# Two chained 3x3 convolutions with group norm: layer 1 takes its two bands on the two halves of the partitions, and shared rows are copied on chip by GpSimd

## The chip, the cores and the metric

The kernel runs on one core of one Trainium2 chip. The time is device microseconds of one execution, and the time before is the median of three runs. The profile is of one further execution of the same program, and its own time stands beside the median in the table below.

## What is computed

Eight images of 8 channels with 1024x1024 float32 values go through two layers. Each layer normalises the channels in four groups of two over the whole image, convolves with a 3x3 kernel and adds the result to its input:

```python
    def _gn(v, G=4, eps=1e-5):
        ...
        m = jnp.mean(g, axis=(2, 3, 4), keepdims=True)
        s = jnp.var(g, axis=(2, 3, 4), keepdims=True)
        return ((g - m) / jnp.sqrt(s + eps)).reshape(v.shape)
    ...
    x = x + _L0_conv_ref(_gn(x), L0_conv_weight, L0_conv_bias)
    x = x + _L1_conv_ref(_gn(x), L1_conv_weight, L1_conv_bias)
```

The mean and variance of a layer's whole input must be known before its first row is convolved. The scale, the mean and the residual are folded into the weights and the bias, so that a convolution is nothing but matrix products.

## The kernel before

The work is done in **windows**: one layer of one pair of images. `WINDOWS` holds eight: layer 0 of pairs 0 and 1, layer 1 of pair 0, layer 0 of pair 2, layer 1 of pair 1, layer 0 of pair 3, layer 1 of pairs 2 and 3. I number them 0 to 7; windows 2, 4, 6 and 7 are layer 1. Ahead of window 0 there is a stretch of some 200 us in which the statistics of pair 0 are read from `x`. The statistics of the later pairs are read during windows 0 to 4 (`load_stat` on SyncE, `take_x` on VectorE): one 1 MB tile per unit in window 0, one for every two units in windows 1 to 4, none in windows 5 to 7.

A window has 86 **units** of work (`STEPS`): 85 of 12 output rows and a last one of four. A unit has two **bands** of six output rows, and a band needs eight input rows: its own six and one more at each end. The contraction runs over 64 partitions, eight rows times eight channels, and gives 64 partitions of output, of which 48 are used. So four small products (two images, two bands) stand side by side in the 128x128 array, and a unit is 24 matrix products of 512 columns in the program, which the trace shows as 48 instructions at L574.

In the tile `x_tile`, which has a ring of four slots (`RING`), an image lies on one half of the partitions and the two bands lie one behind the other in the free dimension. Both layers do so. Layer 1 gets its input from `mid_dram`, which layer 0 has written as rows of (row, channel). Since adjacent bands share two rows, every unit loads 16 rows of both images for 12 rows of output.

In a step of the window's loop, for unit `u`, the engines do this, each in its own queue (`in_order` writes five units out, loops over 15 times four, and writes 21 out):

- TensorE (`convolve`) waits for the eviction of unit `u-2`, whose PSUM half it takes over, and for the load of unit `u`, and then convolves.
- ScalarE (`evict`, then `load`) waits for the convolution of `u`, evicts image 0, and issues the loads of unit `u+4` into the slot that `u` has left. In layer 1 the eviction is two operations of 64 partitions, one for each band.
- VectorE (`evict` in layer 1, at L657) evicts image 1 in the same way. In layer 0 it takes statistics of the result instead (`take_mid`, L633). In the windows with statistics, every other unit has the four operations of `take_x` ahead of this.
- GpSimd (`wait_for_result`, `store`) waits for the evictions of `u` and issues the two stores. At the ends of windows it also writes the zero-padding columns (`write_pads`, L369).

Near the end of a window (units 69 to 81) the constants of the next one are made: aggregates of statistics, two small products, a root, the weights and the bias (`prepare`).

Of the kernel before, what the change touches and what calls it, by code (L numbers as in the profile page):

```python
# [6 lines left out]
ALU = mybir.AluOpType  # L7
ACT = mybir.ActivationFunctionType
AX_X = mybir.AxisListType.X

P = 128
# [14 lines left out]

ROWS_IN = 8
# [7 lines left out]
LAST_ROWS = SIDE - LAST_ROW  # L35
LAST_IN = SIDE - ROWS_IN
# [17 lines left out]
COLS0 = VALID + CH * ROWS_IN + VALID  # L54
COLS1 = VALID + CH * ROWS_OUT + VALID
INNER, TOP, BOTTOM = range(3)

# [41 lines left out]
class Unit:  # L99


    def __init__(self, win, b, k=0):
        self.win, self.b, self.k = win, b, k
        self.last = b == LAST
        self.n = k * RING + b
        self.bank = b % 2
# [50 lines left out]
def rows_of_kind(kind):  # L157

    first = {INNER: 1, TOP: 0, BOTTOM: ROWS_IN - LAST_ROWS}[kind]
    return first, min(ROWS_OUT, ROWS_IN - first)  # L160


def conv_preact_blocks(nc: bass.Bass, x: bass.AP, taps: bass.AP, bias_in: bass.AP,
# [5 lines left out]
    with ExitStack() as ctx:  # L169
# [10 lines left out]
        band0 = sb("band0", [P, KW, COLS0])  # L180
        ident0 = sb("ident0", [P, COLS0])
        band1 = sb("band1", [P, 3, KW, COLS1])
        ident1 = sb("ident1", [P, 3, COLS1])
        by_row = sb("by_row", [P, KW, HALF])
# [3 lines left out]
        own_group = sb("own_group", [P, 2, BOTH])  # L188
        mid_group = sb("mid_group", [P, 2, GROUPS])
        average = sb("average", [P, P])  # L190
        wts0 = sb("wts0", [P, 2, KW, COLS0])
        wts1 = sb("wts1", [P, 2, 3, KW, COLS1])
        bias = sb("bias", [P, 2, 3, 2])
# [6 lines left out]
        mv_mid = sb("mv_mid", [P, 2, 2, 2])  # L200
        share = sb("share", [P, 2, BOTH])
        mean = sb("mean", [P, BOTH])
        shift = sb("shift", [P, 2, BOTH])
# [4 lines left out]
        picked = sb("picked", [P, 2, BOTH])  # L208
        own_mean = sb("own_mean", [P, 1])
        own_rstd = sb("own_rstd", [P, 1])  # L210
        taken = sb("taken", [P, 1])
# [3 lines left out]
        SETUP = 16 * (4 * ROWS_IN + 2)  # L215
        bands_zeroed = sem("bands_zeroed")
        constants = sem("constants")
        CONSTANTS = 9
# [4 lines left out]
        stat_used = sem("stat_used")  # L223
        unit_begun, results_seen = sem("unit_begun"), sem("results_seen")
# [12 lines left out]
        def row_in(unit, band=0):  # L237

            if unit.last:
                return LAST_IN  # L240
            if isinstance(unit.n, int):
                return max(UNIT_ROWS * unit.n + ROWS_OUT * band - 1, 0)
            return unit.n * UNIT_ROWS + (ROWS_OUT * band - 1)
# [44 lines left out]
        def _(pool):  # L288
            pool.memset(ident0[:, :], 0.0)
            pool.memset(ident1[:, :, :], 0.0)  # L290
            pool.memset(own_group[:, :, :], 0.0)
# [83 lines left out]
            for win in WINDOWS:  # L375
                def step(unit, in_loop):
# [3 lines left out]
                    if following is not None and following.b < RING and not in_loop \  # L380
                            and following.win is not win:
                        if following.b == 0:
                            pool.wait_ge(pad_known, following.win.w + 1)
# [515 lines left out]
```

## Time and profile before

| What | Value |
|---|---|
| Median of three runs | 4434.4 us (4412.5 to 4435.24) |
| The profiled execution | 4430.1 us |
| Its span, first to last instruction | 4428.1 us |
| TensorE busy | 3760.2 us (85%) |
| VectorE busy | 2458.7 us (56%) |
| ScalarE busy | 1500.4 us (34%) |
| GpSimd busy | 713.8 us (16%) |
| Moved by DMA | 1524.67 MB, mean 344 GB/s |
| Chain that ended last | TensorE 50%, DMA 42%, VectorE 4%, the rest 4% |

The chain of waits is followed back from the last instruction, at each step to what released it. The share of 42% for DMA is therefore time in which the next convolution waited for nothing but a load. Transfers of one queue overlap, so a long landing time can be a queue and not a slow transfer. The DMA share of a stretch adds up packets, which include their own waiting, so 1.0 does not prove that no more could be moved; the rate in GB/s beside it says more.

### The profile page before, as it was taken

What the parts mean: (1) busy time and instruction counts of PE and PEld (TensorE: products, weight loads), DVE (VectorE), ACT (ScalarE), POOL (GpSimd) and SP (SyncE); (2) the same over time, 40 slices, a digit from 0 to 9 for tenths busy, and PEclk for the clock granted to TensorE, in tenths of its full rate; (3) what the DMA queues carried; (4) which work ended last, traced back from release to release, by engine and by line L of the source; (5) the groups of instructions that cost most, each with busy time, mean ns of one, the idle gap of its engine ahead of it and who ended that gap; (6) DMA issues with size and microseconds to landing.
All of it is one profiled execution on the core that took longest, in us unless ns stands there. A gap on an engine that the chain in (4) does not pass through costs nothing.

```text
span 4428.1 us, 88413 instructions
## 1 busy us (share of the span) xinstructions
PE 3760.2 (85%) x33328; PEld 1523.8 (34%) x33328; DVE 2458.7 (56%) x3384; ACT 1500.4 (34%) x1389; POOL 713.8 (16%) x1441
## 2 busy tenths in 40 slices
PE   0187778988899888898889977899999999999998
PEld 0032223433333333343333323334444334344343
DVE  7866666555565555555556555564445544554444
ACT  0032223433333333333333333334443344434443
POOL 0011111111111111111111111112121111111121
PEclk9999999999999999999999999999999999999999
DMA  9899999999999999999999999999999999999998
GB/s 348 341 361 376 371 368 351 333 375 374 374 354 323 329 333 330 328 334 375 376 375 342 322 329 336 338 331 327 355 359 344 320 331 342 332 331 329 339 343 295
DMA packets 388575, 1524.67 MB, mean 344 GB/s; under 512 B 49376, under 2 KB 49504, under 8 KB 355680
## 3 DMA queue, kind: packets, MB, share of 16 engines
q10 hardware_dynamic: 198368, 717.45, 52.2%
q0 software_dynamic: 153216, 536.96, 31.7%
q1 hardware_dynamic: 36864, 268.45, 16.4%
q8 instruction: 94, 1.54, 0.1%
q14 instruction: 33, 0.27, 0.0%
HBM read 985.80 MB, written 536.87 MB: 344 GB/s over the span
## 4 chain that ended last, share of the span: by engine, by line
PE 50%; DMA 42%; DVE 4%; issue 2%; ACTq 2%; ACT 1%; DVEq 0%; POOL 0%; POOLq 0%; SPq 0%
PE conv L574 50%; DMA x_tile<-mid_dram 22%; DMA x_tile<-x_dram 18%; DVE bn_x L623 2%; DMA stat_tile<-x_dram 1%; ACTq L446 1%; ACTq L465 1%; DVE bn_mid L633 1%; ACT out_tile L428 0%; ACT out_tile L436 0%; DVE out_tile L657 0%; DVEq L623 0%; DVE mv_x L662 0%; DVE mv_mid L668 0%; DVE bn_mid L786 0%
## 5 line engine op out<-in xcount | busy, mean ns | idle before, releaser
L574 PE MATMUL conv<-x_tile,wts 64*64 64x512 f32 x32832 | 3740.8, 606 | 455.1 <-issue 218.5
L574 PEld LDWEIGHTS conv<-x_tile,wts 64*64 64x64 f32 x32832 | 1501.7, 136 | 2675.2 <-issue 2623.5
L657 DVE TENSOR_SCALAR out_tile<-conv,bias 64x1024 f32<-64x1024 f32 x684 | 878.0, 1284 | 998.3 <-PE conv L574 992.8
L633 DVE BATCH_NORM_STATS2 bn_mid<-out_tile 128x512 f32 (+1 forms) x1376 | 850.0, 680 | 925.5 <-ACT out_tile L428 890.9
L436 ACT ACTIVATE out_tile<-conv,bias 64x1024 f32<-64x1024 f32 x684 | 759.5, 1110 | 1324.2 <-PE conv L574 1319.9
L428 ACT ACTIVATE out_tile<-conv,bias 128x1024 f32<-128x1024 f32 x680 | 720.6, 1111 | 1369.2 <-PE conv L574 1369.2
L623 DVE BATCH_NORM_STATS2 bn_x<-stat_tile 128x512 f32 (+1 forms) x1024 | 630.4, 679 | 29.1 <-DMA stat_tile<-x_dram 26.3
L349 POOL DMA_DIRECT2D mid_dram<-out_tile x688 | 346.9, 506 | 1779.6 <-ACT out_tile L428 1658.3
L361 POOL DMA_DIRECT2D out_dram<-out_tile x680 | 348.4, 514 | 1718.7 <-DVE out_tile L657 1632.5
L504 PE MATMUL conv<-share,average 128*128 128x8 f32 x24 | 4.2, 271 | 201.2 <-DVE share L676 201.2
L504 PEld LDWEIGHTS conv<-share,average 128*128 128x128 f32 x24 | 3.5, 199 | 206.9 <-issue 206.9
L477 ACT ACTIVATE root<-var 128x8 f32<-128x8 f32 x8 | 1.7, 208 | 167.5 <-DVE var L720 167.4
L668 DVE BATCH_NORM_AGGREGATE mv_mid<-bn_mid 128x2 f32<-128x1020 f32 (+1 forms) x16 | 39.5, 2471 | 0.1
L369 POOL COPY x_tile<-pad 128x4 f32<-128x4 f32 x32 | 6.3, 202 | 164.2 <-DVE pad L747 164.2
L662 DVE BATCH_NORM_AGGREGATE mv_x<-bn_x 128x2 f32<-128x192 f32 x32 | 29.9, 985 | 0.3
L549 PEld LDWEIGHTS conv<-taken,band 64*64 64x64 f32 x384 | 16.5, 144 | 6.4 <-issue 3.9
L549 PE MATMUL conv<-taken,band 64*64 64x1 f32 x384 | 16.3, 201 | 2.3 <-DVE taken L745 2.3
L422 ACT ACTIVATE out_tile<-conv,bias 64x1024 f32<-64x1024 f32 x8 | 8.9, 1109 | 24.8 <-PE conv L574 24.7
L477 ACT ACT_TABLE_LOAD x1 | 1.3, 1283 | 34.8 <-issue 34.8
L356 POOL DMA_DIRECT2D out_dram<-out_tile x16 | 7.8, 495 | 10.3 <-DVE out_tile L657 10.3
L424 ACT ACTIVATE out_tile<-conv,bias 64x1024 f32<-64x1024 f32 x8 | 8.9, 1109 | 0.1
L553 PE MATMUL conv<-bias_col,ident 64*64 64x1 f32 x64 | 8.0, 193 | 0.0
(54 smaller groups left out, 66.7 us busy)
## 6 DMA issues: line engine op xcount, KB each, us to landing
x_tile<-x_dram ACTq DMA_DIRECT2D x680, 512.0 KB, 11.9
x_tile<-mid_dram ACTq DMA_DIRECT2D x680, 512.0 KB, 12.9
stat_tile<-x_dram SPq DMA_DIRECT2D x256, 1024.0 KB, 10.0
mid_dram<-out_tile POOLq DMA_DIRECT2D x680, 384.0 KB, 8.9
out_dram<-out_tile POOLq DMA_DIRECT2D x680, 384.0 KB, 9.3
x_tile<-x_dram ACTq DMA_DIRECT2D x8, 256.0 KB
x_tile<-mid_dram ACTq DMA_DIRECT2D x8, 256.0 KB
mid_dram<-out_tile POOLq DMA_DIRECT2D x8, 128.0 KB, 6.2
```

Source lines behind the costliest of these rows:

```text
L349: pool.dma_start(mid[win.image + i, bass.ds(unit.n * OUT_ROWS, rows), :], out_tile[VALID:VALID + rows, slot, i]) \
L361: pool.dma_start(pair[:, bass.ds(unit.n * UNIT_ROWS + band * ROWS_OUT, ROWS_OUT), :], out_tile[VALID:VALID + OUT_ROWS, slot, band]) \
L428: last = act.activation(out_tile[0:parts, slot, i], conv[0:parts, bank, i], ACT.Identity, bias=bias[0:parts, win.parity, edge, i:i + 1])
L436: last = act.activation(out_tile[0:HALF, slot, band], conv[half, bank, 0], ACT.Identity, bias=bias[half, win.parity, kind, 0:1])
L446: act.dma_start(x_tile[:, slot, band, 1:SIDE + 1], rows.rearrange("n c r w -> (n c) r w")) \
L465: act.dma_start(x_tile[half, slot, :, 1:SIDE + 1], both) \
L549: last = nc.tensor.matmul(to, band1[half, kind, kw, own] if layer else band0[half, kw, own], taken[half, :], start=(kw == 0), stop=(not la ...
L574: last = nc.tensor.matmul(conv[HALF * band:HALF * (band + 1), bank, i, c:c + BANK], weights(unit, i, band, kw), x_tile[HALF * i:HALF * (i ...
L623: last = dve.bn_stats(bn_x[:, bass.ds(t * STAT_PARTS + q, 1), :].rearrange("p a b -> p (a b)"), stat_tile[:, s, q * BANK:(q + 1) * BANK])
L633: last = dve.bn_stats(bn_mid[0:parts, unit.win.pair % 2, i, bass.ds(unit.n * 2 + h, 1), :] .rearrange("p a b -> p (a b)"), out_tile[0:part ...
L657: last = dve.tensor_scalar(out_tile[HALF:P, slot, band], conv[half, bank, 1], bias[half, win.parity, kind, 1:2], None, ALU.add)
L668: return dve.bn_aggr(mv_mid[:, region, i, :], bn_mid[:, of.pair % 2, i, first:end, :] .rearrange("p a b -> p (a b)"))
```

## The change

**Layer 1** keeps a band on each half of the partitions: `x_tile[0:64]` has the first band of both images (one behind the other in the free dimension), `x_tile[64:128]` has the second. The rows lie in an order (`PLACES`) that puts each pair of shared rows on 16 partitions that start at a multiple of 32.

**Loads of layer 1** bring 12 rows of both images, each row once: 80 partitions and 16 partitions, in two transfers. The four shared rows of a unit are not loaded. `copy_first_halo` copies the first band's upper two rows from the unit before (16 partitions, two images of 1024 columns), and `copy_second_halo` copies the second band's upper two rows from the first band of the same unit. Both are `tensor_copy` on GpSimd, and GpSimd issues them for unit `u+2` in step `u`, behind the stores of unit `u`. The first unit of a window loads its upper edge separately (`edge_loaded`).

**New waits.** TensorE waits for `first_halo` and `second_halo` of a unit. GpSimd waits for the loads of units `u+1` and `u+2`. ScalarE waits for `first_halo` of unit `u+1` before it loads over unit `u`.

**Evictions of layer 1** become one operation of 128 partitions for ScalarE (first band) and one for VectorE (second band), where each had two of 64.

**Layer 0** computes rows 12n+1 to 12n+12 in unit n, where it computed 12n to 12n+11, so that a unit of layer 1 finds its 12 rows in one run; unit 0 stores one row more. Its loads stay at 16 rows. The order of rows within `mid_dram` is changed through the columns of the weights (`BLOCKS0`). Statistics of `mid` have three regions where they had two, and the weights of layer 1 are made for each image.

```diff
             def store(unit):
...
+            def copy_first_halo(unit):
+
+                earlier = unit.before(1)
+                pool.wait_ge(x_loaded[earlier.slot], (earlier.turn + 1) * 32)
+                pool.sem_inc(results_seen)
+                pool.wait_ge(pads_written, pads[0])
+                pool.tensor_copy(x_tile[0:PAIR, unit.slot, :, 1:SIDE + 1],
+                                 x_tile[HALF:HALF + PAIR, earlier.slot, :, 1:SIDE + 1]) \
+                    .then_inc(first_halo, 1)
...
+            def copy_second_halo(unit):
+
+                pool.wait_ge(x_loaded[unit.slot], (unit.turn + 1) * 32)
+                pool.sem_inc(results_seen)
+                pool.wait_ge(pads_written, pads[0])
+                pool.tensor_copy(x_tile[HALF + HALF // 2:HALF + HALF // 2 + PAIR, unit.slot, :,
+                                        1:SIDE + 1],
+                                 x_tile[HALF // 2:HALF // 2 + PAIR, unit.slot, :, 1:SIDE + 1]) \
+                    .then_inc(second_halo, 1)
...
                 def step(unit, in_loop):
                     wait_for_result(unit)
                     store(unit)
...
+                    following = unit.after(2)
+                    if following is not None and following.win.layer == 1 and following.b:
+                        copy_first_halo(following)
+                    if following is not None and following.win.layer == 1 and not following.last:
+                        copy_second_halo(following)
...
             def evict(unit):
...
-                for band in range(1 if unit.last else BANDS):
-                    half = slice(HALF * band, HALF * (band + 1))
-                    kind = edge if band == 0 else INNER
-                    last = act.activation(out_tile[0:HALF, slot, band], conv[half, bank, 0],
-                                          ACT.Identity, bias=bias[half, win.parity, kind, 0:1])
+                else:
+                    last = act.activation(out_tile[:, slot, 0], conv[:, bank, 0], ACT.Identity,
+                                          bias=bias1[:, win.parity, unit.kind:unit.kind + 1])
                 last.then_inc(evicted_a, 1)
...
             def load(unit):
...
-                        act.dma_start(x_tile[half, slot, :, 1:SIDE + 1], both) \
-                          .then_inc(x_loaded[slot], 16)
+                def load_rows(part, first, rows, done):
+                    both = mid[win.image:win.image + 2, bass.ds(first, rows), :]
+                    act.dma_start(x_tile[part:part + rows, slot, :, 1:SIDE + 1],
+                                  both.rearrange("n r w -> r n w")).then_inc(done, 16)
...
+                if unit.kind == TOP:
+                    load_rows(CH, 0, CH, edge_loaded)
+                load_rows(VALID, first, MID_PARTS, x_loaded[slot])
+                load_rows(P - PAIR, first + MID_PARTS, PAIR, x_loaded[slot])
...
+                        neighbour = unit.after(1)
+                        if win.layer == 1 and neighbour is not None and neighbour.win is win:
+                            act.wait_ge(first_halo, halos_through(neighbour))
                         load(following)
...
             def convolve(unit, read=None):
                 win, slot, bank = unit.win, unit.slot, unit.bank
                 pe.wait_ge(x_loaded[slot], (unit.turn + 1) * 32)
+                if win.layer == 1:
+                    if unit.kind == TOP:
+                        pe.wait_ge(edge_loaded, 16 * (same_layer_before(win) + 1))
+                    else:
+                        pe.wait_ge(first_halo, halos_through(unit))
+                    if not unit.last:
+                        pe.wait_ge(second_halo, halos_through(unit) + 1)
...
-                    last = dve.tensor_scalar(out_tile[HALF:P, slot, band], conv[half, bank, 1],
-                                             bias[half, win.parity, kind, 1:2], None, ALU.add)
-                last.then_inc(evicted_v, 1)
+                dve.tensor_scalar(out_tile[:, slot, 1], conv[:, bank, 1],
+                                  bias1[:, win.parity, INNER:INNER + 1], None, ALU.add) \
+                    .then_inc(evicted_v, 1)
```

GpSimd in the loop of a layer 1 window, one step. Before, the step is a wait for both evictions and two stores (an `ISA` row here prepares the address of the DMA behind it):

```order
L338 REGISTER_ALU
L341 REGISTER_ALU [waits evicted_a]
L361 ISA [waits evicted_v]
L361 DMA out_dram<-out_tile 16x6x1024
L361 ISA
L361 DMA out_dram<-out_tile 16x6x1024
```

Now the two copies for the unit after next stand behind the stores, and each waits for a load:

```order
L354 REGISTER_ALU
L357 REGISTER_ALU [waits evicted_a]
L387 ISA [waits evicted_v]
L387 DMA out_dram<-out_tile 16x6x1024
L387 ISA
L387 DMA out_dram<-out_tile 16x6x1024
L407 COPY x_tile<-x_tile 16x2x1024 [waits x_loaded0,pads_written]
L418 COPY x_tile<-x_tile 16x2x1024 [waits x_loaded1,pads_written]
```

The copies moved in behind the wait for the evictions of the step's own unit; nothing of them stands ahead of it.

ScalarE in the same loop, one step. Before, two evictions and two loads of 64 partitions:

```order
L407 REGISTER_ALU
L436 ACTIVATE out_tile<-conv,bias 64x1024 [waits stored1,conv_done]
L436 ACTIVATE out_tile<-conv,bias 64x1024
L465 ISA
L465 DMA x_tile<-mid_dram 64x2x1024
L465 ISA
L465 DMA x_tile<-mid_dram 64x2x1024
```

Now one eviction, a wait for the copy that reads the slot's old rows, and the two smaller loads:

```order
L471 REGISTER_ALU
L488 ACTIVATE out_tile<-conv,bias 128x1024 [waits stored1,conv_done]
L550 REGISTER_ALU
L510 ISA [waits first_halo]
L510 DMA x_tile<-mid_dram 80x2x1024
L510 ISA
L510 DMA x_tile<-mid_dram 16x2x1024
```

One eviction is gone, and `first_halo` now stands ahead of the loads.

## Rows read from the trace of the kernel before

**Rows 1.** The page's head: busy time of each engine.

```profile
span 4428.1 us, 88413 instructions
PE 3760.2 (85%) x33328; PEld 1523.8 (34%) x33328; DVE 2458.7 (56%) x3384; ACT 1500.4 (34%) x1389; POOL 713.8 (16%) x1441
```

**Rows 2.** Stretches, windows 2, 4, 6, 7: busy (instructions), granted clock, DMA share, GB/s.

```profile
core 0: us, PE busy (x) PEld busy (x) DVE busy (x) ACT busy (x) POOL busy (x), PEclk, DMA share, GB/s
...
1355.80:1934.74 578.94, 489.84 (x4152) 191.48 (x4144) 310.20 (x332) 190.06 (x172) 89.85 (x178) 0.94 1.01 328
...
2461.26:3028.96 567.70, 479.93 (x4152) 187.62 (x4144) 310.23 (x332) 190.08 (x172) 89.84 (x178) 0.95 1.01 330
...
3484.32:3957.53 473.21, 454.96 (x4180) 188.02 (x4176) 234.86 (x210) 190.07 (x172) 89.84 (x178) 1.00 1.01 332
3957.53:4419.75 462.22, 443.82 (x4052) 190.77 (x4044) 218.20 (x171) 188.75 (x171) 87.08 (x170) 1.00 1.00 331
```

**Rows 3.** Stretches: the 60 looped units of window 2, then of window 1.

```profile
1389.00:1817.00 428.00, 346.25 (x2857) 130.71 (x2853) 225.98 (x239) 131.02 (x119) 61.61 (x120) 0.92 1.01 333
...
865.00:1243.00 378.00, 330.72 (x2884) 131.12 (x2880) 219.50 (x360) 127.07 (x121) 60.65 (x120) 0.96 1.02 374
```

**Rows 4.** Chain of waits in window 4: start, us, what.

```profile
2775.46 20.42 DMA x_tile<-mid_dram
2795.89 0.14 issue
2796.02 5.42 PE conv L574 x48
2801.50 0.05 issue
```

**Rows 5.** Timeline, window 7's loop: start, us, instruction, count [idle before].

```profile
4192.92 2.58 DVE L657 TENSOR_SCALAR out_tile<-conv,bias 64x1024 f32<-64x1024 f32 x2 [2.57 <-PE conv L574]
...
4193.16 1.37 ACTq L465 DMA_DIRECT2D x_tile<-mid_dram  x2
...
4196.29 1.15 POOL L361 DMA_DIRECT2D out_dram<-out_tile  x2 [4.01 <-DVE out_tile L657]
...
4198.07 1.11 ACT L436 ACTIVATE out_tile<-conv,bias 64x1024 f32<-64x1024 f32 x1 [2.92 <-PE conv L574]
```

**Rows 6.** The page's groups: the longest operation of VectorE ahead of an eviction.

```profile
L668 DVE BATCH_NORM_AGGREGATE mv_mid<-bn_mid 128x2 f32<-128x1020 f32 (+1 forms) x16 | 39.5, 2471 | 0.1
```

**Rows 7.** GpSimd's groups by form: count | busy us, mean ns | idle before.

```profile
L369 POOL COPY x_tile<-pad 128x4 f32<-128x4 f32 x32 | 6.3, 202 | 164.2 <-DVE pad L747 164.2
...
L297 POOL TENSOR_SCALAR_AFFINE_SELECT ident<-one 64x64 f32<-64x64 f32 x2 | 0.6, 290 | 0.1
...
L290 POOL MEMSET ident<- 128x240 f32 x1 | 0.3, 302 | 0.0
...
L313 POOL TENSOR_SCALAR_AFFINE_SELECT own_group<-own_group 128x8 f32<-128x8 f32 x1 | 0.2, 198 | 0.1
...
L291 POOL MEMSET own_group<- 128x16 f32 x1 | 0.1, 111 | 0.0
```

**Rows 8.** GpSimd's timeline at the start and at the end of window 5.

```profile
1.95 0.78 POOL L303 TENSOR_SCALAR_AFFINE_SELECT ident<-one 64x48 f32<-64x48 f32 x3
2.80 0.29 POOL L297 TENSOR_SCALAR_AFFINE_SELECT ident<-one 64x64 f32<-64x64 f32 x1
...
3466.36 1.00 POOL L349 DMA_DIRECT2D mid_dram<-out_tile  x2 [4.15 <-ACT out_tile L428]
3467.35 0.20 POOL L369 COPY x_tile<-pad 128x4 f32<-128x4 f32 x1
```

**Rows 9.** Timeline of TensorE in window 2, behind a long and a short wait.

```profile
1505.78 13.09 PE L574 MATMUL conv<-x_tile,wts 64*64 64x512 f32 x96 [4.61 <-issue]
...
1534.47 5.81 PE L574 MATMUL conv<-x_tile,wts 64*64 64x512 f32 x52 [1.04 <-issue]
```

**Rows 10.** The page's DMA issues: KB each, us to landing.

```profile
x_tile<-mid_dram ACTq DMA_DIRECT2D x680, 512.0 KB, 12.9
```

More of the change, by code:

```diff
@@ new lines, in _ @@
+                for row in range(1, ROWS_OUT + 1):
+                    alone(pool.affine_select(
+                        ident1[half, VALID + row - 1:VALID + CH * ROWS_OUT:ROWS_OUT],
+                        one[half, 0:CH], [[-1, CH]], ALU.is_equal, 0.0, -PLACES[i][row], 1))
+            alone(pool.affine_select(own_group[:, 0, 0], one[:, 0:BOTH], [[-2 * ROWS_IN, BOTH]],
+                                     ALU.is_ge, 0.0, 0, 1))
+            alone(pool.affine_select(own_group[:, 0, 0], own_group[:, 0, 0], [[2 * ROWS_IN, BOTH]],
+                                     ALU.is_ge, 0.0, 2 * ROWS_IN - 1, -1))
@@ new lines, in _ @@
+            for region, steps, start, end, first, below in (
+                    (0, UNITS, 0, P, VALID, VALID + OUT_ROWS),
+                    (1, 1, 0, HALF // 2, PAIR, 2 * PAIR),
+                    (1, 1, HALF // 2, HALF, PAIR, PAIR + CH),
+                    (2, 1, 0, HALF // 2, CH, 2 * CH)):
+                part = mid_group[start:end, region]
+                alone(pool.tensor_scalar(part, same_group[start:end, 0:CH:GROUP_CH],
+                                         float(ROWS * GROUP_CH * P * steps * SIDE / GROUP_SIZE),
+                                         0.0, ALU.mult, ALU.add))
+                alone(pool.affine_select(part, part, [[0, GROUPS]], ALU.is_ge, 0.0, -first, 1))
+                alone(pool.affine_select(part, part, [[0, GROUPS]], ALU.is_ge, 0.0, below - 1, -1))
@@ L415, in evict @@
                         act.wait_ge(mid_taken, earlier.layer_count + 1)
-                edge = BOTTOM if unit.last else TOP if isinstance(unit.n, int) and unit.n == 0 \
-                    else INNER
                 if win.layer == 0:
@@ L516, in var_sum @@
                 last.then_inc(var_summed, 1)
-            def columns(layer, kind, i, band):
-                if layer:
-                    first = VALID * i
-                elif band:
-                    first = VALID + CH
-                else:
-                    first = {INNER: CH, TOP: 0, BOTTOM: 4 * CH}[kind]
-                return slice(first, first + HALF)
-            def weights(unit, i, band, kw):
-                win = unit.win
-                half = slice(HALF * i, HALF * (i + 1))
-                top = isinstance(unit.n, int) and unit.n == 0 and band == 0
-                kind = BOTTOM if unit.last else TOP if top else INNER
-                own = columns(win.layer, kind, i, band)
-                if win.layer == 0:
-                    return wts0[half, win.parity, kw, own]
-                return wts1[half, win.parity, kind, kw, own]
@@ L677, in mean_shares @@
                     return
-                for region in range(2):
+                for region in range(3):
                     for i in range(2):
@@ L699, in var_shares @@
                     return
-                for region in range(2):
+                for region in range(3):
                     for i in range(2):
```

377 lines of the change are left out of this document (197 added, 180 removed).

## The prediction

> **What bounds the kernel now.** I read the page's head first, then the stretches by window, then the chain of waits, then the timeline of one step. The head [rows 1] makes TensorE the busiest engine at 85%, and GpSimd at 16% looks idle. That share is an average over stages, so the windows decide. Each stretch of [rows 2] reaches from the first eviction of a layer 1 window to the first of the next, 86 units (85 in window 7, which ends with its last eviction). That gives 578.94/86 = 6.73 us a unit in window 2, 6.60 in window 4, 5.50 in window 6 and 5.44 in window 7, together 2082 us. The other 2348 us of the profiled 4430.1 are layer 0 and the start, which the change leaves as they are but for details.
>
> Windows 2 and 4 are bound by loads. Their looped units take 428/60 = 7.13 us at 333 GB/s [rows 3], and in the chain [rows 4] a load of 20.42 us stands ahead of a convolution of 5.42 us. The bytes agree: a unit loads 1.049 MB, stores 0.786 and reads 0.524 of statistics, 2.359 MB, which at 333 GB/s is 7.08 us. Window 1 moves the same bytes at 374 GB/s in 378/60 = 6.30 us, so 333 is what this stage's transfers reach and no limit of the chip. Windows 6 and 7 have no statistics: 1.835 MB at 333 is 5.51 us, against 5.15 us between two evictions where TensorE never waits (4192.92 to 4198.07) [rows 5]. There both limits are close.
>
> So the bytes that the change saves, four of 16 loaded rows or 0.262 MB a unit, are worth up to 0.8 us a unit in windows 2 and 4, and at most 0.35 us in windows 6 and 7, where TensorE takes over.
>
> **What the change removes.** Loads fall to 0.786 MB a unit. The limit by bytes becomes 2.097/333 = 6.30 us in the looped units with statistics, and 4.7 us without. ScalarE's and VectorE's evictions become one operation each. By [rows 5] two of VectorE's take 2.58 us, one then 1.29. TensorE does the same products on the same four quarters of the array, so 5.15 us stays its floor.
>
> **What it adds, and where that lies.** Two copies of 16 partitions x 2048 elements a unit on GpSimd. The busy share says there is room. The place says otherwise: the copies for unit u+2 stand behind the wait for the evictions of unit u and behind its two stores. TensorE may not begin u+2 before them. It has only the time of unit u+1 in between, 5.15 us. So I add up the loop from the eviction's start of u to that of u+2, two units:
>
> - VectorE's eviction, 1.29 us [rows 5].
> - From its end to the first store's issue: 4196.29 less 4195.50, 0.79 us [rows 5].
> - Two stores, 1.15 us [rows 5]. A copy follows a store without a gap: the pair at 3466.36 ends at 3467.36, the copy starts at 3467.35 [rows 8].
> - Two copies, 2c.
> - Release of TensorE 0.14, convolution 5.42, start of the next eviction 0.05, taken over from the chain with a load as the releaser [rows 4].
>
> That is 8.84 + 2c for two units, or 4.42 + c for one. Here c decides everything, and the trace has no copy of this size. Bounds from the nearest rows [rows 7]: GpSimd's memsets go from 111 ns at 16 elements to 302 at 240, 0.853 ns an element. Its selects, which read and write SBUF and compare, go from 198 ns at 8 elements to 290 at 64, 1.64 ns an element. The small copy of 4 elements takes 202 ns. So c lies between 1.75 us (the memset's slope alone) and 0.20 + 3.36 = 3.56 us. I take the memset's slope and the copy's fixed part, 0.20 + 1.75 = 1.95 us: a copy has one input and no arithmetic, so it is nearer to a memset than to a select. The loop is then 12.74 us, a unit **6.37 us**, and GpSimd itself is busy 1.15 + 3.9 = 5.05 us of it, so it is the order and not the throughput that binds.
>
> The Trainium skill (GPSIMD Engine Reference, Engine selection) calls GpSimd roughly line-rate for operations with one input, which is the slope I took from the memsets; no run here has shown it for a copy. The same page (Performance pitfalls for Q7 kernels) puts an element read at a packed step at about 1.9 cycles, with 1.2 GHz under Specifications; an estimate from that is 3.2 us for 2048 elements, and the total would come out near 5100 us, by the second rival below.
>
> **The sum.** At 6.37 us a unit, a window of 86 takes 548 us. Window 2 gains 31, window 4 gains 20, window 6 loses 75, and window 7 (85 units) loses 79: together +103 us. In the looped units with statistics 6.37 stands beside a limit by bytes of 6.30; where the two are so close the later one wins each time, for which I add 0.1 us over 120 units, +12 (an estimate). Near the ends of windows VectorE has an aggregate of up to 2.47 us ahead of an eviction [rows 6]. Until now the second PSUM half gave cover for it; with the copies behind the eviction there is none. That gives +10, about four such delays. The setup and the weights get a few more short operations, once or eight times, to which I give no term. Against the profiled 4430.1 us: 4430 + 125 = 4555; the median is 4 us above the profiled run, so I say **4560 us**, 2.8% slower. The difference that a measurement of this kernel can tell from none is 0.5%, or 22 us.
>
> What I set at nothing: ScalarE's new wait for `first_halo` of u+1. That copy is done 2.1 us before the convolution of u+1 starts, and so ahead of the loads that wait for it, which follow the end of u. Behind ScalarE's wait only its own loads are queued. GpSimd's waits for loads: the load of u+2 is issued by 1.6 us after the eviction's start of u-2 [rows 5], and must be there when the second copy starts, 5.2 us after that of u. That is 12.7 + 3.6 = 16.3 us, against a median of 12.9 to land [rows 10] with a third more to load than now. Behind these waits stand the next unit's stores, whose ring of four covers some delay. TensorE will idle 6.37 - 5.15 = 1.2 us a unit. Behind a wait of 1.04 us its pace was full, 5.81 us for 52 instructions; behind 4.61 us, 96 took 13.09 where two units need 10.3 [rows 9]. So I take no loss of clock; windows 2 and 4 show 0.94 and 0.95 granted of 2.4 GHz [rows 2], with stretches at 1.2, and should come nearer to 1.
>
> **Rivals.**
>
> 1. *The two copies overlap* (faster). They write different partitions, so different GpSimd cores could work at once. The Trainium skill (GPSIMD Engine Reference, Instruction dispatch) says that a core goes on to the next instruction as soon as its own share is done, which would allow it. The loop is then 8.84 + 1.95 = 10.79, a unit 5.40. Windows 6 and 7 stay as they are (-12 together); in windows 2 and 4 the 60 looped units come down to the byte limit of 6.30 (-50 each), and the rest gives some 10 in window 2: 4434 - 122 = 4310 us. It decides from where both copies together take under 3.3 us: the break-even is a unit of 2082/343 = 6.07. Against it: selects on the upper 64 partitions start at 2.80 us, behind those on the lower 64 that end at 2.73, with no wait between them [rows 8]. Chance 11%; a further 7% for a pair of 3.0 to 3.4 us without overlap, near no change (4400 to 4460).
> 2. *GpSimd becomes the bound itself.* At the select's 1.64 ns an element, c is 3.56 and GpSimd needs 1.15 + 7.12 = 8.3 us a unit, more than the loop's 7.98. Then 343 x 8.3 = 2847, and the total is 4434 + 765 = 5200 us, with TensorE falling to its lower clock on top. For it: the select is the only row that reads and writes. Values of c from 2.4 up belong here, from 4710 us on. Chance 20%, some 12% of it above 5000.
> 3. *Loads land too late for the copies.* In windows 2 and 4 a load took 20.42 us in the chain [rows 4], and 16.3 is allowed now. If bytes do not get cheaper with the new shapes (80 and 16 partitions for two of 64), the looped units stay near 7.0: 0.63 x 120 = 76 more, 4640 us. Against it: fewer bytes are queued. Chance 10%.
> 4. That the change doesn't do what it says can be set aside: the order lists show the smaller loads and the copies.
>
> **How the numbers follow.** The forecast has the remaining 52%, with its own range from c = 1.75 (6.17 us a unit, 4490) to 2.4 (6.82 us, 4713). The range 4330 to 5000 leaves out the faster half of rival 1 (5%) and the upper part of rival 2 (12%). Faster by over 0.5%: rival 1 and a part of the 7%, 0.14. Within 0.5%: the rest of the 7% and the forecast's lower edge, 0.08. Slower: 0.78.
>
> **What would show it.** Right: all four layer 1 windows near 6.4 us a unit, window 6 no better than window 2; the chain there made of GpSimd's copies, VectorE's evictions and TensorE, with loads gone from it; copies of 1.9 to 2.0 us; TensorE waiting for GpSimd some 1.2 us a unit; a rate near 250 GB/s in windows 6 and 7. Wrong: copies that overlap or take under 1.6 us, or over 2.4; units of windows 6 and 7 below 6; loads still in the chain of windows 2 and 4; layer 0's windows changed by more than 5 us each.

## The result, and the profile after

The changed kernel takes 4652.5 us (median of ten runs, 4626.1 to 4660.1), the kernel before 4417.1 us in its ten runs (4398.8 to 4435.2). The ratio is 1.0524, with a 95% interval of 1.0499 to 1.0549: slower, as forecast, and by 235 us where 125 were forecast. The profiled executions differ by 216 us (spans of 4644.5 and 4428.1).

The page of the changed kernel: its head, the chain that ended last, the two copies among the groups, the large loads.

```profile
span 4644.5 us, 89654 instructions
PE 3829.1 (82%) x33232; PEld 1530.1 (33%) x33232; DVE 2036.7 (44%) x3110; ACT 1113.9 (24%) x1041; POOL 1998.0 (43%) x2137
...
PE 48%; DMA 19%; POOL 15%; issue 8%; DVE 8%; ACTq 1%; POOLq 1%; ACT 1%; DVEq 0%; SPq 0%
...
L418 POOL COPY x_tile<-x_tile 16x2048 f32<-16x2048 f32 x340 | 642.1, 1888 | 19.6
L407 POOL COPY x_tile<-x_tile 16x2048 f32<-16x2048 f32 x340 | 639.2, 1880 | 15.0
...
x_tile<-mid_dram ACTq DMA_DIRECT2D x340, 640.0 KB, 6.4
```

Against [rows 1], GpSimd went from 714 to 1998 us, of which the copies are 1281. One copy takes 1.88 us; 1.95 was forecast. The large loads land in 6.4 us in the median (the small ones in 7.8), where those of [rows 10] took 12.9. So they come in time, and no layer 1 load stands in this chain.

The stretches of windows 2, 4, 6 and 7, cut as in [rows 2]; then the loops of windows 2 and 7 (60 units each), and the written-out units at the end of window 7; last, two parts of one convolution in window 7's loop, of which the text below speaks.

```profile
core 0: us, PE busy (x) PEld busy (x) DVE busy (x) ACT busy (x) POOL busy (x), PEclk, DMA share, GB/s
...
1363.62:1940.25 576.63, 487.36 (x4152) 192.31 (x4156) 201.26 (x248) 95.85 (x87) 405.68 (x346) 0.95 0.95 291
...
2466.79:3042.73 575.94, 487.31 (x4152) 191.35 (x4156) 201.22 (x248) 95.87 (x88) 405.77 (x346) 0.95 0.95 288
...
3495.36:4070.39 575.03, 486.51 (x4164) 190.32 (x4164) 132.45 (x137) 95.92 (x87) 409.18 (x348) 0.95 0.83 233
4070.39:4636.20 565.81, 476.72 (x4056) 184.81 (x4056) 109.06 (x85) 94.64 (x85) 403.89 (x339) 0.95 0.82 232
...
1396.09:1808.79 412.70, 344.60 (x2880) 134.93 (x2872) 148.40 (x181) 66.80 (x61) 286.86 (x240) 0.93 0.98 307
4103.55:4512.38 408.83, 342.67 (x2880) 132.79 (x2872) 77.03 (x61) 66.80 (x61) 286.96 (x240) 0.94 0.82 231
4512.38:4636.20 123.82, 107.45 (x936) 41.19 (x936) 25.67 (x20) 22.27 (x20) 90.80 (x78) 1.00 0.82 231
...
4300.06:4303.50 3.44, 3.44 (x20) 1.49 (x24) 0.00 (x0) 0.00 (x0) 3.23 (x4) 0.56 1.03 306
4303.50:4307.18 3.68, 3.68 (x36) 1.46 (x32) 0.00 (x0) 0.00 (x0) 1.45 (x1) 0.95 0.65 227
```

All four windows now need the same time, with statistics or without: one limit holds in all of them. Windows 2 and 4 changed by -2 and +8 us, windows 6 and 7 by +102 and +104, together +211 of the 216 (2082 before, 2293 now). Layer 0 and the start hold the other 5. The granted clock is 0.95 in all four windows, where windows 6 and 7 had 1.00 before. In the loops a unit takes 412.70/60 = 6.88 and 6.81 us; the last 20 units of window 7, written out, take 6.2 at a clock of 1.00.

The chain in window 2, start, us, what: GpSimd and VectorE stand where [rows 4] had the load.

```profile
1505.31 1.30 DVE out_tile L715
...
1508.55 1.88 POOL x_tile L407
...
1510.48 1.90 POOL x_tile L418
1512.38 0.14 issue
1512.52 5.42 PE conv L639 x48
...
1517.96 1.30 DVE out_tile L715
```

This is the forecast's loop, term by term: from 1505.31 to 1517.96 it takes 12.65 us for two units, against 12.74. So the loop was right, and the loss must be in what it does not contain. VectorE's evictions alone, from the timeline of window 7's loop, show it:

```profile
4265.45 1.28 DVE L715 TENSOR_SCALAR out_tile<-conv,bias 128x1024 f32<-128x1024 f32 x1 [6.34 <-PE conv L639]
4270.60 1.28 DVE L715 TENSOR_SCALAR out_tile<-conv,bias 128x1024 f32<-128x1024 f32 x1 [3.87 <-PE conv L639]
4279.94 1.28 DVE L715 TENSOR_SCALAR out_tile<-conv,bias 128x1024 f32<-128x1024 f32 x1 [8.05 <-PE conv L639]
4285.10 1.28 DVE L715 TENSOR_SCALAR out_tile<-conv,bias 128x1024 f32<-128x1024 f32 x1 [3.87 <-PE conv L639]
4292.71 1.28 DVE L715 TENSOR_SCALAR out_tile<-conv,bias 128x1024 f32<-128x1024 f32 x1 [6.33 <-PE conv L639]
4297.87 1.28 DVE L715 TENSOR_SCALAR out_tile<-conv,bias 128x1024 f32<-128x1024 f32 x1 [3.88 <-PE conv L639]
```

The units are not alike. One comes after 5.15 us, the next after 7.6 or 9.3. A pair of 5.15 and 7.6 is the 12.75 of the loop; a pair with 9.3 is 1.7 us longer, and 65 of the 120 pairs of the four loops are such (14.50 us in the mean, against 12.75 for the other 55). What stands in between, in the timeline of the same loop (all engines; some rows left out) and of the written-out units:

```profile
4295.98 1.88 POOL L407 COPY x_tile<-x_tile 16x2048 f32<-16x2048 f32 x1
...
4297.91 1.89 POOL L418 COPY x_tile<-x_tile 16x2048 f32<-16x2048 f32 x1
...
4299.95 1.14 POOL L387 DMA_DIRECT2D out_dram<-out_tile  x2
4300.06 12.23 PE L639 MATMUL conv<-x_tile,wts 64*64 64x512 f32 x96 [2.24 <-POOL x_tile L418]
4301.13 1.88 POOL L407 COPY x_tile<-x_tile 16x2048 f32<-16x2048 f32 x1
...
4314.43 10.64 PE L639 MATMUL conv<-x_tile,wts 64*64 64x512 f32 x96 [2.13 <-POOL x_tile L418]
...
4531.90 5.38 PE L639 MATMUL conv<-x_tile,wts 64*64 64x512 f32 x48 [0.66 <-POOL x_tile L418]
...
4538.33 5.38 PE L639 MATMUL conv<-x_tile,wts 64*64 64x512 f32 x48 [1.05 <-POOL x_tile L418]
```

In the loop GpSimd does two steps in a row: when the copies for one unit end at 4299.8, the next unit has been evicted already, and its stores and copies follow at once. TensorE gets two units soon after each other, runs both without a stop, and then waits 2.2 us. The loop fixes only the sum over two units, not how it is split; why the looped units gather and the written-out ones do not, the traces don't tell. Behind this wait, 96 instructions take 12.23 us; the next 96, behind a wait of 2.13, take 10.64. The last two rows of the windows say where the time went: in the first half of the first unit's convolution the granted clock is 0.56, close to the lower of the two levels (1.2 of 2.4 GHz), then 0.95. In the written-out units the waits are 0.66 and 1.05 us in turn, and each convolution runs at full pace, 5.38.

The length of the wait does not tell which pairs lose. In window 7's loop a wait of 2.13 us at 4450.70 has the loss (12.18 us for 96 instructions) and one of 2.36 at 4465.24 has none (10.54); in window 6 one of 3.38 us at 3769.83 has none either. In most of window 7's loop slow and full pairs take turns. What picks them stays open.

In numbers: the loops take 1644.5 us for 240 units, 116 more than 240 x 6.37; the 103 written-out units take 648.9, 7 less than at 6.37; with the +103 forecast that is the +211. The slow pairs hold 65 x 1.75 = 114 of the 116.

### The profile page after: what moved, and what is told of

It is laid out like the page before. It is cut to its first block, busy times and chain, and to the rows that moved or that the text cites. A ratio compares the mean times of both kernels' runs of the same rounds, so it can differ in the third digit from the quotient of the medians.

```text
span 4644.5 us, 89654 instructions
## 1 busy us (share of the span) xinstructions
PE 3829.1 (82%) x33232; PEld 1530.1 (33%) x33232; DVE 2036.7 (44%) x3110; ACT 1113.9 (24%) x1041; POOL 1998.0 (43%) x2137
## 4 chain that ended last, share of the span: by engine, by line
PE 48%; DMA 19%; POOL 15%; issue 8%; DVE 8%; ACTq 1%; POOLq 1%; ACT 1%; DVEq 0%; SPq 0%
PE conv L639 48%; DMA x_tile<-x_dram 18%; POOL x_tile L418 7%; POOL x_tile L407 7%; DVE out_tile L715 5%; DVE bn_x L688 2%; DMA stat_tile<-x_dram 1%; POOL out_dram L387 1%; ACTq L497 1%; DVE bn_mid L698 1%; ACT out_tile L483 1%; POOLq L387 0%; DVEq L688 0%; DVE mv_x L720 0%; ACT out_tile L488 0%
## 5 line engine op out<-in xcount | busy, mean ns | idle before, releaser
L639 PE MATMUL conv<-x_tile,wts 64*64 64x512 f32 x32832 | 3810.3, 614 | 601.1 <-POOL x_tile L418 355.5
L715 DVE TENSOR_SCALAR out_tile<-conv,bias 128x1024 f32<-128x1024 f32 x340 | 436.4, 1284 | 1630.6 <-PE conv L639 1630.6
L483 ACT ACTIVATE out_tile<-conv,bias 128x1024 f32<-128x1024 f32 x688 | 728.6, 1110 | 1404.3 <-PE conv L639 1404.3
L488 ACT ACTIVATE out_tile<-conv,bias 128x1024 f32<-128x1024 f32 x344 | 383.0, 1113 | 1916.3 <-PE conv L639 1652.3
L418 POOL COPY x_tile<-x_tile 16x2048 f32<-16x2048 f32 x340 | 642.1, 1888 | 19.6
L407 POOL COPY x_tile<-x_tile 16x2048 f32<-16x2048 f32 x340 | 639.2, 1880 | 15.0
L726 DVE BATCH_NORM_AGGREGATE mv_mid<-bn_mid 128x2 f32<-128x12 f32 (+1 forms) x24 | 40.1, 1698 | 0.0
L599 PEld LDWEIGHTS conv<-taken,band 64*64 64x64 f32 x144 | 7.2, 134 | 2.3 <-issue 2.3
```

Of the source, the lines that this page charges most:

```text
L407: pool.tensor_copy(x_tile[0:PAIR, unit.slot, :, 1:SIDE + 1], x_tile[HALF:HALF + PAIR, earlier.slot, :, 1:SIDE + 1]) \
L418: pool.tensor_copy(x_tile[HALF + HALF // 2:HALF + HALF // 2 + PAIR, unit.slot, :, 1:SIDE + 1], x_tile[HALF // 2:HALF // 2 + PAIR, unit.slo ...
L483: last = act.activation(out_tile[0:parts, slot, i], conv[0:parts, bank, i], ACT.Identity, bias=bias0[0:parts, win.parity, int(unit.last), ...
L488: last = act.activation(out_tile[:, slot, 0], conv[:, bank, 0], ACT.Identity, bias=bias1[:, win.parity, unit.kind:unit.kind + 1])
L639: last = nc.tensor.matmul(to, weights, x_tile[HALF * half:HALF * (half + 1), slot, middle, c + kw:c + kw + BANK], start=(kw == 0), stop=(k ...
L715: dve.tensor_scalar(out_tile[:, slot, 1], conv[:, bank, 1], bias1[:, win.parity, INNER:INNER + 1], None, ALU.add) \
```

## The experiments

The theory after the result: the order costs the loop (GpSimd's copies stand behind the wait for the evictions and behind the stores), and the waits that gather at every second unit cost the clock on top. The rivals: GpSimd's copies are too slow wherever they stand; the bytes saved are worth nothing; or the surplus of 116 us is something else than the clock. Ratios are to the kernel before, run beside each.

**The copies ahead of the wait.** In GpSimd's step the five lines move up:

```diff
                 def step(unit, in_loop):
+                    following = unit.after(2)
+                    if following is not None and following.win.layer == 1 and following.b:
+                        copy_first_halo(following)
+                    if following is not None and following.win.layer == 1 and not following.last:
+                        copy_second_halo(following)
                     wait_for_result(unit)
                     store(unit)
...
-                    following = unit.after(2)
...
-                        copy_second_halo(following)
```

> Edit: GpSimd issues the two copies for unit u+2 ahead of its wait for the evictions of unit u, where the changed kernel issues them behind that wait and the two stores; nothing else. Theory of the place (the copies cost because they stand between the eviction of u and the convolution of u+2): the loop over two units is cut, windows 6 and 7 come down from 6.65 us a unit to 5.2 to 5.8 (GpSimd's own cycle is 5.15 us where it never waits, in the changed kernel's timeline), windows 2 and 4 to the limit by bytes, 6.3 us in their 60 looped units; in all about 4325 us (4270 to 4390), faster than both. Rival (GpSimd has too much work, wherever it stands): units stay above 6.2 us and the total above 4550.

Measured: 4239.0 us, ratio 0.9625 (0.9587 to 0.9663). The same instructions in another order turn 5.2% slower into 3.7% faster. The loops of windows 6 and 7 take 5.15 us a unit, TensorE's floor, those of windows 2 and 4 take 6.06, under the forecast's 6.30; the total lies below the forecast's 4270 to 4390. GpSimd's timeline in window 7 shows nothing else than copies and stores, one step in about 4.9 us:

```profile
3801.90 1.88 POOL L407 COPY x_tile<-x_tile 16x2048 f32<-16x2048 f32 x1
...
3803.84 1.89 POOL L418 COPY x_tile<-x_tile 16x2048 f32<-16x2048 f32 x1
3805.68 1.02 POOL L387 DMA_DIRECT2D out_dram<-out_tile  x2
3806.74 1.88 POOL L407 COPY x_tile<-x_tile 16x2048 f32<-16x2048 f32 x1
```

So GpSimd's throughput suffices, just, and the order was the loss.

**Work for TensorE in its waits.** The changed kernel, with one more matmul of zeros per layer 1 unit:

```diff
                 win, slot, bank = unit.win, unit.slot, unit.bank
+                if win.layer == 1 and read is None and 2 <= unit.b < LAST:
+                    nc.tensor.matmul(conv[:, bank, 1, 0:BANK], average[:, :], unused[:, :],
+                                     start=True, stop=True)
                 pe.wait_ge(x_loaded[slot], (unit.turn + 1) * 32)
```

> Edit: in layer 1, TensorE does one product of 128x128 with 512 columns of zeros ahead of each unit's waits, into PSUM that the unit then overwrites; work is added and none taken away. Theory of the clock (the loop itself costs 6.38 us a unit as predicted; the rest comes from waits of 2.2 us that gather ahead of every second unit, after which TensorE runs at its lower clock): the product of some 0.9 us fills a part of each wait, the units of 9.3 us vanish, looped units fall from 6.85 to about 6.4 us, and the total falls by some 110 us to 4540. Rival (9.3 us comes from late loads or from GpSimd): the added 0.9 us changes nothing or makes units longer, total 4650 to 4950.

Measured: 4562.9 us, ratio 1.0359 (1.0325 to 1.0394), against the changed kernel's 1.0524: by these ratios some 73 us faster, with work added. The loops take 6.41 to 6.43 us a unit, as forecast; the total is 23 us above the forecast. The loop of window 6, and two units of the timeline of window 7:

```profile
3479.32:3865.28 385.96, 383.86 (x3001) 132.77 (x3001) 77.06 (x60) 66.83 (x60) 284.44 (x240) 1.00 0.87 244
```

```profile
4201.38 1.12 PE L613 MATMUL conv<-unused,average 128*128 128x512 f32 x2
...
4202.55 5.38 PE L642 MATMUL conv<-x_tile,wts 64*64 64x512 f32 x48
...
4203.57 1.14 POOL L387 DMA_DIRECT2D out_dram<-out_tile  x2 [1.28 <-DVE out_tile L718]
...
4207.86 1.13 PE L613 MATMUL conv<-unused,average 128*128 128x512 f32 x2
...
4208.92 5.38 PE L642 MATMUL conv<-x_tile,wts 64*64 64x512 f32 x48
```

The clock is 1.00 in the whole loop, and every convolution takes 5.38. But TensorE no longer waits here at all: product and convolution follow each other with hardly a gap, and it is busy for 383.86 of the loop's 385.96 us. Its own work makes the 12.86 us of a pair, a little more than the 12.65 to 12.75 of the copies' loop, which runs along behind it. So this run doesn't measure the forecast's 6.37 without the loss of clock, and that 4562.9 lies near 4560 is chance. What it shows is that with the waits filled the clock stays up and the units of 9.3 us are gone, and that loads and copies keep up with a pair in 12.86 us, so they did not make the surplus. The units are also spaced evenly again (GpSimd waits 1.28 us here, where in the changed kernel it did two steps in a row); the run doesn't part the filled wait from the even spacing.

**Copies of half the size** (one image in place of two):

```diff
-                pool.tensor_copy(x_tile[0:PAIR, unit.slot, :, 1:SIDE + 1],
-                                 x_tile[HALF:HALF + PAIR, earlier.slot, :, 1:SIDE + 1]) \
+                pool.tensor_copy(x_tile[0:PAIR, unit.slot, 0, 1:SIDE + 1],
+                                 x_tile[HALF:HALF + PAIR, earlier.slot, 0, 1:SIDE + 1]) \
```

> Edit: both copies take one image, 1024 elements where 2048 are needed, so the shared rows of the second image are left out. Formula of the prediction (a unit takes 4.42 us + c): c falls from 1.88 to about 1.03, a unit to 5.5 us in windows 6 and 7, with waits too short to cost clock; windows 2 and 4 at the limit by bytes, 6.3 in the loop; total 4350. Rival (the length of the copies is not what counts, but their waits and the order): units stay above 6 us, total above 4500.

Measured: 4278.8 us, ratio 0.9709 (0.9676 to 0.9743). The copy's group, and the loops of windows 2 and 6:

```profile
L418 POOL COPY x_tile<-x_tile 16x1024 f32<-16x1024 f32 x340 | 353.4, 1039 | 77.6 <-DMA x_tile<-mid_dram 61.3
```

```profile
1381.28:1731.43 350.15, 319.08 (x2880) 125.26 (x2872) 148.40 (x180) 66.88 (x60) 183.36 (x237) 1.00 1.01 357
3834.97:4168.28 333.31, 317.93 (x2880) 123.73 (x2872) 77.04 (x60) 66.88 (x61) 183.25 (x237) 1.00 0.96 283
```

In window 6 the unit is 5.56 us, where 4.42 + 1.04 gives 5.46: the price per copy enters the loop as the forecast had it, and with short waits the clock stays at 1.00. In window 2 the unit is 5.84, under the 6.30 that the forecast took from 333 GB/s: these transfers reach 357. That is most of the 71 us by which the total falls short of the forecast's 4350.

**The stores behind the copies**, the copies still behind the wait:

```diff
                     wait_for_result(unit)
+                    following = unit.after(2)
...
+                        copy_second_halo(following)
                     store(unit)
```

> Edit: GpSimd still waits for the evictions of unit u first, but issues the two copies for u+2 ahead of the stores of u and not behind them. Theory of the place: from the end of the eviction to the first copy it took 1.98 us in the changed kernel (4294.00 to 4295.98), of which some 0.2 is left; the loop over two units falls from 12.75 to 11.0 us, a unit to 5.5 in windows 6 and 7 and to 5.7 to 6.1 in the loops of windows 2 and 4, total 4290 (4260 to 4330), near the 4279 of the run with halved copies, which takes about as much out of the loop. Rival (what the early copies gained was the wait for the evictions, and the stores count for little): units of 6.2 us or more, total above 4450.

Measured: 4354.1 us, ratio 0.9652 (0.9602 to 0.9703), on another chip, where the kernel before takes 4510.7 us. The loops of windows 6 and 7 take 5.55 us a unit at a clock of 1.00, as forecast. Those of windows 2 and 4 take 6.38 and 6.30, where 5.7 to 6.1 was forecast, and so the total lies above its range. Transfers are slower on that chip: the kernel before with fewer rows, below, takes 6.13 us a unit in these loops there and 5.86 elsewhere. Ratios from there are lower too (0.9426 for 0.9551 with that kernel), so 0.9652 is not to be set beside 0.9625. GpSimd's timeline in window 7, where VectorE's eviction begins at 4101.82:

```profile
4103.37 1.88 POOL L407 COPY x_tile<-x_tile 16x2048 f32<-16x2048 f32 x1 [1.09 <-DVE out_tile L715]
...
4105.31 1.89 POOL L418 COPY x_tile<-x_tile 16x2048 f32<-16x2048 f32 x1
...
4107.15 1.02 POOL L387 DMA_DIRECT2D out_dram<-out_tile  x2
```

The copy starts 0.27 us after the eviction's end, where the forecast had 0.79 to a first store; with 1.15 of stores gone too, the loop is 12.74 - 0.52 - 1.15 = 11.07 for two, 5.54 a unit. So the two stores and their preparation, a small matter by busy time, held more than half of the loss in windows 6 and 7.

**No copies at all**, with the waits for them removed from TensorE and ScalarE:

```diff
-                        copy_first_halo(following)
...
-                        copy_second_halo(following)
...
-                        pe.wait_ge(first_halo, halos_through(unit))
```

> Edit: both copies and all waits for them are left out, so the four shared rows of each unit are not filled; loads, evictions and layer 0 are those of the changed kernel. It is the floor of the change. If the copies' place is all that makes it slow: 5.15 us a unit in windows 6 and 7, 6.3 in the loops of windows 2 and 4 if these stay at 333 GB/s, total 4265; if the rate rises to the 374 of window 1, 5.6 there and 4180. Rival (the new loads or evictions are slow themselves): windows 6 and 7 above 5.6 us, total above 4400.

Measured: 4182.5 us, ratio 0.9504 (0.9464 to 0.9544); again in the second series:

> The kernel without copies and without waits for them (the shared rows are left out) once more on this chip: the floor of the change. 40 to 70 us under the one with early copies, all of it in windows 2 and 4, if these copies cost nothing where no statistics are read.

4185.1 us, ratio 0.9497 (0.9472 to 0.9521). The forecast's second case has come, the one with the higher rate. The run shows the most that the copies can give back: by the ratios, some 450 us below the changed kernel.

**The bytes alone.** The kernel before, each load with six rows of each band where it had eight (12 of an image for 16), nothing else:

```diff
-                        rows = mid[win.image + i, bass.ds(first * CH, HALF), :]
+                        rows = mid[win.image + i, bass.ds(first * CH, CH * ROWS_OUT), :]
...
-                        act.dma_start(x_tile[half, slot, :, 1:SIDE + 1], both) \
+                        part = slice(HALF * i, HALF * i + CH * ROWS_OUT)
+                        act.dma_start(x_tile[part, slot, :, 1:SIDE + 1], both) \
```

> Edit of the kernel before: layer 1 loads six of the eight rows of each band (48 partitions for 64 of each image, so as many bytes as the changed kernel), the other two rows are left out and stay stale; evictions, layout and all else as before. It is the saving of bytes alone. If the bytes are all: looped units of windows 2 and 4 like the run without copies, 5.7 us, windows 6 and 7 at 5.15 to 5.2, total 4180 to 4200. Rival (the new layout gives part of it, by transfers of 80 partitions that go faster or by single evictions): the rate stays at 333 GB/s and the looped units at 6.3, total about 4255 or above.

Measured: 4251.3 us, ratio 0.9426 (0.9374 to 0.9478), on the chip where the kernel before takes 4510.7 us; so it was run again on one chip with the run without copies:

> The kernel before with 12 loaded rows for 16 (the shared rows are left out) once more on this chip: bytes alone, old layout. If the bytes are all, it equals the run without copies within 10 us. If the new layout (80 and 16 partitions, whole-width evictions) gives a part, it is slower than that run by 20 to 60 us, in windows 2 and 4.

4213.4 us, ratio 0.9551 (0.9523 to 0.9578). The saved bytes are worth 4.5%, nearly all that the new layout without copies brings (5.0%); the 28 us between them are the case in which the new layout gives a part. The loops of window 2 without copies, and of the kernel before with fewer rows:

```profile
1376.63:1716.55 339.92, 317.10 (x2876) 129.54 (x2868) 148.38 (x180) 66.81 (x60) 61.24 (x120) 1.00 1.01 368
```

```profile
1377.50:1729.20 351.70, 318.44 (x2876) 126.92 (x2868) 228.21 (x241) 133.13 (x121) 60.62 (x118) 1.00 1.01 356
```

5.67 and 5.86 us a unit at 368 and 356 GB/s, against 7.13 at 333 in [rows 3]. Windows 6 and 7 take 5.15 in both. Why the same kind of load moves more bytes a second when it moves fewer in all, no run here tells, nor where the other 0.5% of the layout comes from.

**The copies on two engines.** The order of the first experiment, with the second copy on VectorE, ahead of its eviction:

```diff
+                    ahead = unit.after(2)
+                    if ahead is not None and ahead.win.layer == 1 and not ahead.last:
+                        dve.wait_ge(x_loaded[ahead.slot], (ahead.turn + 1) * 32)
+                        dve.sem_inc(results_seen_v)
+                        dve.tensor_copy(x_tile[HALF + HALF // 2:HALF + HALF // 2 + PAIR, ahead.slot, :,
...
+                            .then_inc(second_halo, 1)
                     if win.layer:
                         evict(unit)
```

> Edit: as the run with early copies, and the second copy of each unit goes to VectorE, ahead of its eviction of unit u. In the run with early copies windows 6 and 7 already stand at TensorE's 5.15 us, and the looped units of windows 2 and 4 take 6.06 us where the run without copies has 5.73. If GpSimd's wait for late loads in its queue of 5 us a unit is what costs these 0.33 us, the looped units fall to 5.8 or so, total 4210 (4190 to 4230). Rival (the copies only have to be done so much earlier than TensorE needs the load, whoever does them; or the two engines hold each other up): no gain, 4235 to 4300.

Measured: 4268.4 us, ratio 0.9473 (0.9423 to 0.9523), on the chip with 4510.7. Beside the one-engine order on one chip:

> The kernel with the second copy on VectorE once more, beside the one with both on GpSimd. If GpSimd's queue is what costs 0.33 us in the loops of windows 2 and 4, it is 20 to 40 us faster than the one with early copies. Rival (the copies only need the loads earlier, or the engines hold each other up, as copies of 1.95 for 1.88 us and stores of 0.60 for 0.51 in its trace say): equal or slower by up to 30 us.

> The kernel with early copies once more, beside the next three on one chip, since the kernel before took 4401 us beside the first four runs and 4511 beside the next three, on different chips. If the chip only scales windows 2 and 4: windows 6 and 7 at 5.15 us a unit again, ratio to the kernel before 0.94 to 0.97.

4227.1 us, ratio 0.9589 (0.9567 to 0.9611) with two engines, and 4245.8, ratio 0.9635 (0.9612 to 0.9658) with one. Both are far faster than the kernel before and the changed one, and the split is the fastest of all that compute everything, by 19 us. The forecast was 20 to 40 us, from looped units of 5.8 us in windows 2 and 4. They take 5.91 and 6.09, with one engine 6.06 and 6.08. Between the two profiled executions windows 2 and 4 differ by 10 and 1 us, and windows 0 and 1, in which hardly anything is copied, by 12. So it is not shown that GpSimd's queue is what costs in windows 2 and 4; the forecast's rival stands. The copies of the split on both engines, with min/median/max in ns:

```profile
L920 DVE COPY x_tile<-x_tile x340: 1220/1223/2959, 1335.1 to 4203.2; 16x2048 f32<-16x2048 f32 x170
...
L408 POOL COPY x_tile<-x_tile x340: 1879/1880/2947, 1339.5 to 4208.2; 16x2048 f32<-16x2048 f32 x170
```

And what remains with all copies on GpSimd ahead of the wait: the loop of window 2, then the waits (us in total, times, longest).

```profile
1381.74:1745.73 363.99, 322.58 (x2876) 131.23 (x2868) 148.40 (x180) 66.83 (x60) 280.29 (x237) 0.98 1.01 342
```

```profile
POOL x_tile L418 <- DMA x_tile<-mid_dram: 159.5, 81, 3.5
PE conv L639 <- POOL x_tile L418: 82.5, 58, 2.6
```

Ahead of the wait a copy needs its load a whole step earlier, and GpSimd waits for it; stores and later copies queue behind. Against the run without copies this order costs 4245.8 - 4185.1 = 61 us. Of the 62 us between the profiled executions 43 lie in windows 2 and 4 and 4 in windows 6 and 7, whose loops take 5.15 with and without copies; the rest lies in layer 0 and is not explained by copies.

## Why the prediction was right in direction and too small

- **What bounds it: right.** GpSimd's copies, behind the eviction and the stores, end last in all four windows. The chain shows the terms, and the runs moved them one by one, in us a unit in the loops of windows 6 and 7 (6.85 and 6.81 in the changed kernel): the place 5.15, the stores 5.55, the size 5.56.
- **The price of a copy: right.** 1.88 us for the 1.95 taken from the memset's slope: less the small copy's 0.20 of [rows 7] it is 0.82 ns an element, as the memsets' 0.853, and the halved copies give 0.83 (1888 less 1039 ns for 1024 elements). The Trainium skill (GPSIMD Engine Reference, Engine selection) calls operations with one input roughly line-rate, and the copies agree; the 3.2 us estimated from 1.9 cycles a read (same page, Performance pitfalls for Q7 kernels) is not what they show. The total beside it was also added up wrongly: in the prediction's own loop 3.2 us make 7.62 a unit and some 4970 us, not 5100.
- **The step that failed:** "TensorE will idle 6.37 - 5.15 = 1.2 us a unit ... So I take no loss of clock; windows 2 and 4 ... should come nearer to 1." The 1.2 is a mean. The loop was added up over two units, which fixes only their sum. Split evenly the waits cost nothing (written-out units, 0.66 and 1.05 us); gathered at every second unit they are mostly 2.1 to 2.4 us and lie between the two rows of [rows 9], 1.04 at full pace and 4.61 with loss. There the clock fell in about half of the pairs, 1.75 us each, 114 of the surplus of 116 us. The granted clock of windows 6 and 7 fell from 1.00 to 0.95, and that of windows 2 and 4 stayed at 0.95. With the waits filled by an added product it stayed at 1.00.
- **Two small terms were too large** and hid a part of this miss. The 12 us for two close limits came to some 4 us: the loops of windows 2 and 4 take 824 us together, those of windows 6 and 7 820. No byte limit stands at 6.30; window 2's loop ran at 5.67 and 5.86 without the copies' limit. The 10 us for the aggregates ahead of evictions came to some 6 us: VectorE's last 19 steps from one eviction to the next take 120.6 to 120.8 us in windows 2, 4 and 6, which make constants for the next window, and 118.7 in window 7.
- **Set at nothing, rightly:** GpSimd's waits for loads (they land in 6.4 us; the copies' groups show 35 us of idle time ahead of 680), and ScalarE's new wait. Layer 0's windows moved by 5 us at most.
- **The rivals.** Overlapping copies: refuted, the second starts 0.05 us after the first ends in the chain. GpSimd as the bound: not at 1.88 us, and with the copies ahead of the wait its 4.9 us a step fits into 5.15. Late loads: no layer 1 load is in the chain of the change, but this wait comes up as soon as the copies are moved ahead.

## What to carry to other kernels

In a queue that runs in order, a step's place decides, not its engine's busy share: put what others wait for ahead of the wait and the stores, and ask then what it needs earlier. A loop over two units gives their sum; before a mean wait is called harmless, work out where the waits fall, since one long wait can cost what two short ones don't. Price a saving by itself (here, the bytes alone in the old layout) before building the layout that pays for it.

## What the runs showed of the hardware, unexpected

- Waits of TensorE of 2.1 to 2.4 us at every second unit were followed by a loss of some 1.7 us in 65 of 120 cases, with a granted clock of 0.56 in the first half of the convolution looked at; the length of the wait did not tell which. Waits of 0.66 and 1.05 us in each unit cost nothing, and 1.1 us of added work per unit made the kernel some 73 us faster.
- VectorE's copy of 16 x 2048 takes 1.22 us in the median and up to 2.96 in the split kernel, where GpSimd's also reach 2.95 for 1.88 (the same copy takes 1.90 at most with both on GpSimd). The Trainium skill (SBUF — State Buffer, Who interferes with whom) names the pair of ports that these two engines share as the one place where engines lock each other out; these rows agree.
- In window 2's loop 333 GB/s were moved with 16 rows of an image loaded per unit, and 356 and 368 with 12 (342 on the chip where the kernel before takes 4510.7 us); the reason is open.
